# Layer 0 of a four-layer graph attention kernel: three of eight weight blocks in rounded parts, a mask of two slots, and mask pieces moved from VectorE to ScalarE

**Profiler page.** How to read it: one execution, slowest core, us unless ns; L and a number is a source line. 1 busy time by engine, 2 the same in 40 slices (tenths; PEclk the granted TensorE clock), 3 DMA queues, 4 the chain that set the end, 5 groups by cost and what they waited for, 6 DMA issues and landing times.

```text
span 3247.6 us, 46968 instructions
## 1 busy us (share of the span) xinstructions
PE 3155.7 (97%) x11295; PEld 1982.6 (61%) x11295; DVE 3111.8 (96%) x6670; ACT 1643.6 (51%) x2733; POOL 1833.3 (56%) x1538
## 2 busy tenths in 40 slices
PE   7999999999998899999899999999999999999998
PEld 4555555555554688888566666666655565656665
DVE  8999999999998999999999999999999999999998
ACT  6777777777775400000554444444455444444543
POOL 2433433333343310011788878878888787787876
PEclk9999999999999899999999999999999999999999
DMA  8888888888886343434222222222212222222220
GB/s 318 334 344 342 333 342 341 337 349 333 335 349 241 110 152 138 162 140 151 76 90 94 84 81 97 81 95 87 81 72 81 84 94 84 81 97 80 86 83 33
DMA packets 87408, 559.50 MB, mean 172 GB/s; under 512 B 10384, under 2 KB 11536, under 8 KB 21776
## 3 DMA queue, kind: packets, MB, share of 16 engines
q1 hardware_dynamic: 75840, 541.10, 43.8%
q10 hardware_dynamic: 11472, 17.44, 1.4%
HBM read 474.62 MB, written 71.30 MB: 168 GB/s over the span
## 4 chain that ended last, share of the span: by engine, by line
PE 56%; issue 16%; POOL 13%; DVE 11%; ACT 3%; POOLq 0%; DMA 0%; DVEq 0%; ACTq 0%
PE ps L1024 14%; PE ps L1030 12%; PE ps L967 12%; POOL split_lo L432 9%; DVE split L1295 4%; PE ps L1010 3%; PE ps L1039 3%; PE ps L1040 3%; DVE full L1295 3%; POOL low L450 3%; PE ps L848 2%; PE ps L961 2%; PE ps L999 1%; PE ps L937 1%; ACT bytes_in L539 1%
## 5 line engine op out<-in xcount | busy, mean ns | idle before, releaser
L432 POOL TENSOR_TENSOR split_lo<-split,split_hi 128x512 fp32r<-128x512 f32 x1024 | 1291.7, 1295 | 284.2 <-ACT split_hi L787 279.6
L1295 DVE SCALAR_TENSOR_TENSOR full<-ps,ccol,mask 128x512 f32<-128x512 f32 x1792 | 1298.9, 742 | 26.0 <-PE ps L887 4.7
L1030 PE MATMUL ps<-full,y_full 128*128 128x512 f32 x2048 | 1050.2, 594 | 6.0 <-DVE full L1295 6.0
L787 ACT ACTIVATE split_hi<-split 128x512 fp32r<-128x512 f32 x1024 | 618.8, 628 | 690.9 <-DVE split L1295 658.3
L1295 DVE SCALAR_TENSOR_TENSOR split<-ps,ccol,mask 128x512 f32<-128x512 f32 x1280 | 946.9, 740 | 0.0
L1010 PE MATMUL ps<-split_lo,y_split_r 128*128 128x512 f32 x1024 | 790.1, 772 | 3.1 <-POOL split_lo L432 3.1
L967 PE MATMUL ps<-full,y 128*128 128x512 f32 x1536 | 764.0, 594 | 4.1 <-DVE full L1295 4.1
L450 POOL TENSOR_TENSOR low<-split,high 128x512 fp32r<-128x512 f32 x256 | 337.9, 1320 | 577.2 <-ACT high L734 577.2
L1024 PE MATMUL ps<-bits_r,y_r 128*128 128x512 f32 x2048 | 473.0, 392 | 9.3 <-POOL y_r L440 5.3
L1030 PEld LDWEIGHTS ps<-full,y_full 128*128 128x128 f32 x2048 | 382.8, 189 | 95.8 <-DVE full L1295 6.3
L1024 PEld LDWEIGHTS ps<-bits_r,y_r 128*128 128x128 f32 x2048 | 384.1, 189 | 91.7 <-POOL y_r L440 10.0
(11 more groups left out here) (142 smaller groups left out, 2531.5 us busy)
## 6 DMA issues: line engine op xcount, KB each, us to landing
adj_in<-in_adj_dram SPq DMA_DIRECT2D x256, 1024.0 KB, 6.8
mask<-mask_scratch SPq DMA_DIRECT2D x192, 1024.0 KB, 4.8
mask_scratch<-mask SPq DMA_DIRECT2D x64, 1024.0 KB, 4.2
X<-Xnew ACTq DMA_DIRECT2D x48, 256.0 KB, 4.1
X<-in_x_dram SPq DMA_DIRECT2D x4, 1024.0 KB, 11.6
out_dram<-Xnew ACTq DMA_DIRECT2D x16, 256.0 KB, 2.0
arows<-in_L_gnn_a_dram ACTq DMA_DIRECT2D x1, 128.0 KB, 6.0
W<-in_L_gnn_W_fc_dram ACTq DMA_DIRECT2D x1, 64.0 KB, 10.0
```

The costliest lines, as they stand in the source:

```text
L432: nc.gpsimd.tensor_tensor(split_lo[:, c % RING, :], split[:, c % RING, :], split_hi[:, c % RING, :].bitcast(F32), ALU.subtract).then_inc(l ...
L787: nc.scalar.activation(split_hi[:, c % RING, :], split[:, c % RING, :], ACT.Copy)\
L1030: pe.matmul(to, y_full[:, c, :], full[:, c % RING, :], start=opens, stop=False, skip_group_check=True).then_inc(full_free, 1)
L1295: done = nc.vector.scalar_tensor_tensor(weights, rows.rearrange("p (t i) -> p t i", t=TILES), ccols[l % 2][:, bass.ds(PB * m + c * 2 + b, ...
```

**Starting point.**

| what | value |
|---|---|
| time, median of 3 (lowest to highest) | 3251.25 us (3247.9 to 3251.26) |
| profiled execution: time, span | 3249.37 us, 3247.6 us |
| busy share of the span: TensorE, VectorE, ScalarE, GpSimd | 97%, 96%, 51%, 56% |
| 500 to 800 us (inside layer 0), busy of 300 us: TensorE, VectorE, ScalarE, GpSimd | 294.06, 294.32, 227.85, 114.08 |
| same stretch: granted TensorE clock, DMA share, GB/s | 1.00, 0.86, 341 |
| ScalarE's copy of a turned piece, mean, 100 to 1000 us | 1018 ns |
| VectorE's comparison of a piece, mean, 100 to 1000 us | 1420 ns |
| the second block of the third part starts, in two superblocks that follow each other | 583.23 and 645.64 us |
| TensorE idle ahead of high passes (released by ScalarE), 100 to 1000 us | 11.7 us in 14 waits |
| TensorE idle ahead of low passes (released by GpSimd), 100 to 1000 us | 4.9 us in 14 waits |

**Task.**

```python
def _L0_gnn_ref(h, adj, a):
    h1 = h @ a[:d]; h2 = h @ a[d:]
    e = leaky_relu(h1 + h2.T, negative_slope=0.01)
    attention = softmax(where(adj > 0, e, NEG_BIG), axis=1)
    return attention @ h
...
x = _layernorm(x + _L0_gnn_ref(x, adj, L0_gnn_a), axis=-1)
x = _layernorm(x + _L1_gnn_ref(x, adj, ...), axis=-1)
x = _layernorm(x + _L2_gnn_ref(x, adj, ...), axis=-1)
x = _layernorm(x + _L3_gnn_ref(x, adj, ...), axis=-1)
```

**Modification.** Of eight blocks, five are full and three rounded (before: six and two), so that a part has ten full blocks and six rounded ones; `ORDER0` gives the order in which each eight is taken. The rings of rounded blocks grow from 4 and 2 slots to 6 and 3. The mask in SBUF has two slots in layer 0, which the parts take in turn; the other two parts' room for the later layers is a tensor of its own that lies where layer 0's tensors lay. VectorE compares one piece of four (before: two) and ScalarE squashes three; the second piece's sigmoid stands after the second copy. ScalarE copies a turned piece as 512 float32 elements instead of 1024 uint16.

```diff
-SPLITS0 = 4
-HALVES0 = 2
+SPLITS0 = 6
+HALVES0 = 3
+SLOTS0 = 2
+OCT = 8
+F8 = 5
+ORDER0 = [0, 1, 5, 2, 3, 6, 4, 7]
...
+OPENED = 2
-COMPARED = 2
+COMPARED = 1
...
-        mask = sb("mask", [P, PARTS, TILES * PCOLS], U8)
+        mask = sb("mask", [P, SLOTS0, TILES * PCOLS], U8)
...
+        mask_b = sb("mask_b", [P, PARTS - SLOTS0, TILES * PCOLS], U8)
...
-        def is_split0(c, b):
-            return b == 1 and c % 2 == 1
+        def at0(c, b):
+
+            n = 2 * c + b
+            return OCT * (n // OCT) + ORDER0[n % OCT]
+
+        def is_split0(k):
+            return k % OCT >= F8
...
             def keep_piece(s, m, t):
                 n = (s * PARTS + m) * TILES + t
                 act.wait_ge(piece_turned, n + 1)
-                if t == 0 and not (isinstance(s, int) and s == 0):
-
-                    act.wait_ge(split0_made, split0_count(s - 1, QUADS * (m + 1)))
-                    act.wait_ge(mask_saved[m], 16 * s)
-                nc.scalar.activation(halves[:, m, t, :], ps[:, 4 + t % 2, :].bitcast(U16), ACT.Copy)\
+                if t == 0 and m >= SLOTS0:
+
+                    act.wait_ge(split0_made, split0_count(s, PS * (m - SLOTS0 + 1)))
+                    act.wait_ge(mask_saved[m - SLOTS0], 16 * (s + 1))
+                elif t == 0 and not (isinstance(s, int) and s == 0):
+
+                    act.wait_ge(split0_made, split0_count(s - 1, PS * (m + SLOTS0 + 1)))
+                    act.wait_ge(mask_saved[m + SLOTS0], 16 * s)
+                nc.scalar.activation(turned[:, m % SLOTS0, t, :], ps[:, 4 + t % 2, :], ACT.Copy)\
                     .then_inc(piece_kept, 1)
...
                 if first:
-                    high_weights0(s, 0, 1)
+                    high_weights0(s, 0, 0)
                 for m in range(PARTS):
                     end = m == PARTS - 1
+
+                    def squash_next(t):
+                        if m + 2 < PARTS or not last:
+                            squash_piece(s if m + 2 < PARTS else s + 1, (m + 2) % PARTS, t)
+
                     if m == 0 and not first:
                         keep_sums(0, s - 1)
                     for t in range(TILES):
                         if t in (1, 3):
-                            high_weights0(s, m, t + 2)
+                            high_weights0(s, m, (t + 1) // 2)
                         if not end or not last:
                             keep_piece(s if not end else s + 1, (m + 1) % PARTS, t)
...
-                    for t in range(COMPARED, TILES):
-                        if t == TILES - 1:
-                            high_weights0(s, m, CHUNKS - 1)
-                        if m + 2 < PARTS or not last:
-                            squash_piece(s if m + 2 < PARTS else s + 1, (m + 2) % PARTS, t)
+                        if t == 1:
+                            squash_next(1)
+                    high_weights0(s, m, 3)
+                    squash_next(2)
+                    high_weights0(s, m, 4)
+                    squash_next(3)
+                    high_weights0(s, m, 5)
                     if m == 0 and not last:
                         high_diag(0, s + 1)
                     if not end or not last:
-                        high_weights0(s if not end else s + 1, (m + 1) % PARTS, 1)
+                        high_weights0(s if not end else s + 1, (m + 1) % PARTS, 0)
...
                             else:
-                                f = full0_of(m, 2 * c + b)
+                                f = full0_of(m, k)
                                 pe.wait_ge(full0_made, full0_count(s, f + 1))
                                 pe.matmul(to, y0[:, f, :], full0[:, f % RING, :], start=opens and b == 0, stop=False,
                                           skip_group_check=True).then_inc(full0_free, 1)
-                                if owed is not None and b == 0:
+                                if owed is not None:
                                     low_pass(owed, False)
                                     owed = None
```

More of the change, by code:

```diff
@@ L14 @@
 RING = 8
-SPLITS0 = 4
-HALVES0 = 2
+SPLITS0 = 6
[4 more added lines that the diff above has]
+ORDER0 = [0, 1, 5, 2, 3, 6, 4, 7]
 QB = 4
 QUADS = PB // QB
+OCTS = PB // OCT
+S8 = OCT - F8
+PF = OCTS * F8
+PS = OCTS * S8
+THIRDS = [0, 3, 6, 8, 10]
+SIXTHS = [0, 2, 4, 5, 6]
 LAYERS = 4
@@ L129, in gat4 @@
             low0 = sb("low0", [P, HALVES0, W], F32R, stack)
-            y0 = sb("y0", [P, 3 * NB // QB, D], F32, stack)
-            y0_r = sb("y0_r", [P, NB // QB, 2, D], F32R, stack)
-            y0_raw = sb("y0_raw", [P, QUADS, D], F32, stack)
+            y0 = sb("y0", [P, PARTS * PF, D], F32, stack)
+            y0_r = sb("y0_r", [P, PARTS * PS, 2, D], F32R, stack)
+            y0_raw = sb("y0_raw", [P, PS, D], F32, stack)
             arows[0] = sb("arows0", [P, 2, D], F32, stack)
@@ L250, in gat4, with words_of, quads_of @@
         adj_v = adj.rearrange("(s p b) (m j) -> s b m p j", p=P, b=QB, m=PARTS)
-        words = mask[:, :, :].bitcast(I32)
-        halves = mask[:, :, :].rearrange("p m (t w) -> p m t w", t=TILES).bitcast(U16)
-        quads = mask[:, :, :].rearrange("p m (t c i b) -> p m t c i b", t=TILES, c=QUADS, b=QB)
+        def words_of(m):
+            return (mask[:, m, :] if m < SLOTS0 else mask_b[:, m - SLOTS0, :]).bitcast(I32)
+        def quads_of(l, m):
+            part = mask[:, m % SLOTS0, :] if l == 0 or m < SLOTS0 else mask_b[:, m - SLOTS0, :]
+            return part.rearrange("p (t c i b) -> p t c i b", t=TILES, c=QUADS, b=QB)
+        turned = mask[:, :, :].rearrange("p m (t w) -> p m t w", t=TILES).bitcast(F32)
         bytes32 = bytes_in[:, :, :].bitcast(F32)
@@ L285, in w_count, with split0_of, fulls_of @@
             return s_before[l] + s
-        def is_split0(c, b):
-            return b == 1 and c % 2 == 1
+        def at0(c, b):
[3 more added lines that the diff above has]
+            return k % OCT >= F8
         def full0_of(m, k):
-            return 3 * (m * QUADS + k // QB) + k % QB
+            return m * PF + k // OCT * F8 + k % OCT
         def full0_count(s, f):
-            return s * 3 * PARTS * QUADS + f
-        def split0_of(m, c):
-            return m * QUADS + c // 2
+            return s * PARTS * PF + f
+        def split0_of(m, k):
+            return m * PS + k // OCT * S8 + k % OCT - F8
         def split0_count(s, n):
-            return s * PARTS * QUADS + n
+            return s * PARTS * PS + n
+        def fulls_of(j):
+            return [OCT * (i // F8) + i % F8 for i in range(THIRDS[j], THIRDS[j + 1])]
         def split_count(l, s, c):
@@ L332, in load_piece @@
                 if not (isinstance(g, int) and g == 0):
-                    if t >= COMPARED:
-                        if isinstance(g, int) and g == 1:
-                            sp.wait_ge(piece_first, t - COMPARED + 1)
-                        else:
-                            sp.wait_ge(piece_squashed, (g - 2) * SQUASHED + t - COMPARED + 1)
-                    elif isinstance(g, int) and g == 1:
-                        sp.wait_ge(piece_early, t + 1)
+                    if isinstance(g, int) and g == 1:
+                        if t >= OPENED:
+                            sp.wait_ge(piece_first, t - OPENED + 1)
+                        else:
+                            sp.wait_ge(piece_early, t + 1)
+                    elif t >= COMPARED:
+                        sp.wait_ge(piece_squashed, (g - 2) * SQUASHED + t - COMPARED + 1)
                     else:
@@ L362, in superblock0 @@
                     sp.sem_inc(sp_waited, 1)
-                    sp.dma_start(scratch[s, m].bitcast(I32), words[:, m, :]).then_inc(mask_saved[m], 16)
+                    sp.dma_start(scratch[s, m].bitcast(I32), words_of(m % SLOTS0)).then_inc(mask_saved[m], 16)
             superblock0(0, False)
@@ L372, in load_part @@
                 if l == 1 and isinstance(s, int):
-                    sp.wait_ge(split0_made, split0_count(S - 1, QUADS * (m + 1)))
+                    if m < SLOTS0:
+                        sp.wait_ge(mask_saved[m + SLOTS0], 16 * S)
+                        sp.wait_ge(split0_made, split0_count(S - 1, PS * (m + SLOTS0 + 1)))
+                    else:
+                        sp.wait_ge(full0_free, RING + full0_count(S, 0))
                 elif l == 1 or (l == 2 and isinstance(s, int)):
@@ L378, in load_part @@
                 sp.sem_inc(sp_waited, 1)
-                sp.dma_start(words[:, m, :], scratch[s, m].bitcast(I32)).then_inc(mask_loaded[m], 16)
+                sp.dma_start(words_of(m), scratch[s, m].bitcast(I32)).then_inc(mask_loaded[m], 16)
             for l in range(1, LAYERS):
@@ L455, in low_values0 @@
                 pool.wait_ge(y0_high, m + 1)
-                n = slice(QUADS * m, QUADS * (m + 1))
+                n = slice(PS * m, PS * (m + 1))
                 nc.gpsimd.tensor_tensor(y0_r[:, n, 1, :], y0_raw[:, :, :], y0_r[:, n, 0, :].bitcast(F32),
@@ L461, in superblock0 @@
```

(78 more changed lines are left out.)

**Outcome.** Run time went up by 3.2%.

The changed kernel takes 3352.59 us (3351.27 to 3354.91) against 3251.0 us (medians of four executions each): a ratio of 1.0316, interval 1.0298 to 1.0333, so 101.6 us or 3.2% slower. Slower was forecast, but by 47 us; the time lies outside the range. The profiled execution has a span of 3349.8 us.

A forecast was written before the change was run, and what follows sets the result against it. TensorE sets the pace in layer 0, VectorE just behind. Stalls of some 7 us per superblock against 1.4 + 1.9 saved give +3 to +4, over 16 superblocks 45 to 60 us slower: likeliest 3298 us, range 3250 to 3320.

The forecast's parts named there:

- ScalarE's program order: Layer 0, each part: ScalarE's added work fits as a sum, but its order makes TensorE wait for roundings behind sigmoids.
- The wait at the third rounded block: TensorE needs 2.84 us up to it, ScalarE 3.8: about 1.0 us wait; in the second part about 2 us more.
- the sum of the waits: All TensorE stalls in a layer 0 superblock added together: some 7 us.
- the sixth rounding behind two sigmoids: After turn 3, two sigmoids stand before the sixth block's rounding on ScalarE: some 0.6 us more wait.
- The credit: Time saved per superblock: 1.4 us of TensorE work from eight more rounded blocks, plus 1.9 us of stretch.
- the 1.9 us stretch of the second part: Second of a superblock's four parts runs about 1.9 us long; one VectorE comparison fewer per part could remove this.
- +3 to +4: Net change per layer 0 superblock in us: stalls of some 7 against 1.4 + 1.9 saved.
- The likeliest time: Whole kernel: 3298 us, with chance 0.80 of being slower than before.
- VectorE's part: One comparison fewer per part takes 1.42 us off VectorE, which was just behind TensorE in layer 0.
- The rival named in the prediction: Roundings arrive in time as VectorE runs far ahead; 3.3 us saved per superblock, about 3200 us; chance of faster 0.15.

**Why the direction was right and the size wrong.**

**The main cause, ScalarE's program order.** The prediction said that the sum of ScalarE's work fits and its order does not: the third rounding of each part stands behind a copy, a sigmoid and a copy, and TensorE waits for it. The runs show it. With the third rounding alone moved ahead of that sigmoid the kernel took 3283.98 us instead of 3352.59; with the fifth and sixth also ahead of the last two sigmoids, 3249.35, level with the kernel before (ratio 1.0001, 0.9991 to 1.001). The same instructions in another order are thus worth 103 us, as much as the whole loss of 101.6 us (from 3251.0 to 3352.59).

**The wait at the third rounded block, sized about right in sum.** Forecast were 1.0 us per part and 2 more in the second, where the diagonals (ScalarE lays the next superblock's scores on a diagonal for TensorE) and a table load come on top, 6 us in all; measured were 0.4, 2.5, 1.4 and 1.0, or 5.4 per superblock. Parts with the same forecast of 1.0 came out between 0.4 and 1.4, so that the sum fits this well is partly luck.

**The step that failed: the sum of the waits.** The prediction summed its stalls to "some 7 us" per superblock; 10.2 were measured. Its terms were 1.0 us in each part, 2 more in the second part, and 0.6 for the sixth rounding behind two sigmoids. Counted in every part, as the first term is, the 0.6 makes 8.4 in all; 7 comes out only if it is counted once. Not priced at all were 1.4 us at first and second rounded blocks, whose roundings stand behind the diagonals (second part) and the normalisation (third part). Priced too low was the sixth rounding at the end of the superblock: the last block is a rounded one, its low pass follows with no full block to hide GpSimd's 1.28 us, so a late rounding shows in full. That part lost 1.7 us behind its third rounded block, against 0.6 forecast. With the fifth and sixth roundings moved ahead of the last two sigmoids this wait was gone, and the kernel before, which ends a superblock in the same way, has none there; so this too is order. The first superblock came 13.9 us late, not 3 to 4; why it loses more than the others is not shown.

**The credit, about right.** 1.4 us of TensorE's work per superblock and the 1.9 us stretch of the second part were credited as saved. The work fell by 1.7, and the waits that were there before, most of them that stretch, came to 2.3. The net is 10.2 - 2.3 - 1.7 = +6.2 us per superblock, not +3 to +4. The likeliest time was also below the prediction's own sum: 7 - 3.3 = 3.7 us over 16 superblocks are 59 us, and it named 47.

**VectorE's part.** Taking a comparison off VectorE did free it (242.31 of 300 us busy, before 294.32), and that was no use while TensorE waited for ScalarE. It is of use where the roundings come in time: with two blocks of eight rounded as before, and the two mask slots, the wider copy and the third sigmoid kept, the kernel took 3222.22 us, 0.9% faster than before, with TensorE busy 300.00 of 300 us. So the mask half of the change gains, as a whole; the loss comes from the denser roundings in this order. Three of eight in the shipped order with only two sigmoids was still 2.2% slower (3322.17 us): roundings still stood behind sigmoids, a table load and copies, and 8.2 us of waits per superblock were left. The rival named in the prediction, roundings in time and 3200 us, did not come even with the third, fifth and sixth roundings moved early (3249.35): 3.6 us of waits per superblock stayed. Whether a still better order would hide these, or three rounded blocks of eight cost something in any order, is not shown.

The Trainium skill, in "Perfetto Trace Analysis", section "Optimizing Scalar/DVE Operations", says that work may be moved from a saturated VectorE to ScalarE, and that an unsaturated engine which causes bubbles on others may be helped by breaking up instructions. For the first, VectorE was at 294.32 of 300 us, and the move gained with two blocks of eight rounded (3222.22 us against 3251.0, together with the wider copy), but not with three in the shipped order (3352.59). For the second, ScalarE was such an engine, at 226.13 of 300 us, and here moving whole instructions did it. Breaking up the sigmoids was not tried.

**What to carry to other kernels.**

An engine that runs in program order must be checked by deadlines, not by its busy share: between two events of the consumer, add up what stands ahead of the piece that it needs. Put short pieces with a near deadline (roundings of 0.6 us) ahead of long ones with a far one (sigmoids of 2 us), and price every place where a piece can come late, not the first one alone. The last block of a loop deserves a look of its own: nothing stands behind it there to hide a late piece (1.5 us per superblock here).

**What the runs showed of the hardware that was not expected.**

A comparison on VectorE and a subtraction on GpSimd hold each other up when they meet. In the changed kernel, from 100 to 1000 us, 52 of 314 low parts start inside a comparison, one in almost every part of a superblock, and take 1.79 to 1.87 us; all others take at most 1.34. Before, it was one per superblock. The other way round, the comparison grew from 1.23 to 2.24 us where it started inside a low part; with two comparisons per part and the third, fifth and sixth roundings early, 70 of 113 did so, their mean over all was 1706 ns, against 1227 in the changed kernel, and VectorE was full. The Trainium skill, "SBUF — State Buffer", section "Who interferes with whom", says that VectorE in a two-port mode and GpSimd exclude each other for a whole instruction, whichever comes first; the two durations agree with that in kind, and that this comparison runs in such a mode no run here shows.

TensorE's granted clock fell after some of the long waits. In six of the changed kernel's sixteen superblocks it fell to half, the 1.2 GHz level, for 3.4 us, each time soon after the wait at the second part's third rounded block. One of them (the high passes after the wait, then busy us of each engine, granted clock and DMA of the stretch):

```profile
291.07 0.73 PE L1007 MATMUL ps<-high,y_r 128*128 128x512 f32 x2 [2.16 <-ACT high L773]
...
292.30:295.70 3.40, 3.40 (x6) 1.39 (x5) 2.79 (x4) 3.40 (x4) 1.87 (x2) 0.51 0.56 231
```

These superblocks took 68.8 to 69.4 us, the other full ones 68.3 to 68.6, so this is some 2.4 us of the 101.6. The same idle time of 2.16 us in another superblock (ahead of 635.32 us) brought no fall. No other run, and not the kernel before, shows a fall in layer 0 after its first 100 us.
